# Graph aggregation and expert layer: aggregating from the residual's x rows with a scaled adjacency

**Profile.** How to read it: one execution, slowest core, us unless ns; L and a number is a source line. 1 busy time by engine, 2 the same in 40 slices (tenths; PEclk the granted TensorE clock), 3 DMA queues, 4 the chain that set the end, 5 groups by cost and what they waited for, 6 DMA issues and landing times.

```text
span 986.5 us, 20278 instructions
## 1 busy us (share of the span) xinstructions
PE 863.6 (88%) x4809; PEld 693.6 (70%) x4809; DVE 765.2 (78%) x1836; ACT 661.8 (67%) x1862; POOL 731.7 (74%) x917
## 2 busy tenths in 40 slices
PE   5877888785699998999999998999999989999983
PEld 5655555552588887788888887788778766777763
DVE  3999999996477776677777776698888677878775
ACT  5889898994466666566666666466666466666653
POOL 4899999995777776677777671677777577777673
PEclk9999999997699999999999999999999999999997
DMA  6667667662488888688888876799888888888885
GB/s 200 217 218 249 214 238 239 217 225 93 132 267 267 274 263 263 214 268 272 264 270 262 259 246 232 250 297 322 267 276 285 280 282 275 261 277 277 281 273 148
DMA packets 156086, 244.49 MB, mean 248 GB/s; under 512 B 16097, under 2 KB 123041, under 8 KB 156065
## 3 DMA queue, kind: packets, MB, share of 16 engines
q1 hardware_dynamic: 131488, 177.11, 53.6%
q0 software_dynamic: 24576, 67.14, 23.9%
HBM read 160.30 MB, written 83.89 MB: 248 GB/s over the span
## 4 chain that ended last, share of the span: by engine, by line
PE 24%; POOL 22%; issue 17%; DMA 15%; DVE 12%; ACT 9%; POOLq 1%; ACTq 0%; DVEq 0%; SPq 0%
PE bank L274 16%; DMA work_a<-slot_rows,slot_now 9%; POOL work_a L566 7%; POOL xn L550 6%; PE bank L993 5%; DMA xn<-xn_rows,token_now 4%; DVE bank L909 3%; ACT pos_junk L600 3%; POOL posdot L493 3%; DVE bank L905 3%; ACT xn L619 2%; DVE bank L882 1%; POOL norm L506 1%; POOL seen L520 1%; PE bank L949 1%
## 5 line engine op out<-in xcount | busy, mean ns | idle before, releaser
L566 POOL DMA_INDIRECT work_a<-slot_rows,slot_now x256 | 259.1, 1012 | 117.3 <-issue 76.8
L550 POOL DMA_INDIRECT xn<-xn_rows,token_now x248 | 255.8, 1032 | 86.8 <-issue 78.9
L718 ACT ACTIVATE work_a<-work_a,neigh,tok_now 128x256 f32<-128x256 f32 x128 | 69.5, 590 | 74.3 <-DMA work_a<-slot_rows,slot_now 72.8
L766 DVE TENSOR_SCALAR work_a<-slot_iota,rec 128x512 bf16<-128x512 f16 x256 | 103.6, 465 | 11.9 <-ACT pos_junk L600 11.9
L844 DVE TENSOR_TENSOR work_b<-work_b,bank 128x512 f32<-128x512 f32 x64 | 44.1, 688 | 85.4 <-PE bank L274 47.1
L274 PE MATMUL bank<-xT_hi,w_hi 128*128 128x512 f32 x256 | 107.8, 421 | 0.6 <-issue 0.6
L274 PE MATMUL bank<-sw_hi,h_hi 128*128 128x256 f32 x256 | 83.2, 325 | 26.2 <-DVE res L914 26.0
L274 PE MATMUL bank<-xT_hi,sw_hi 128*128 128x512 f32 x256 | 101.4, 396 | 2.8 <-DVE xT_lo L874 2.8
L274 PE MATMUL bank<-xT_hi,w_lo 128*128 128x512 f32 x256 | 102.1, 399 | 0.0
L274 PE MATMUL bank<-xT_lo,w_hi 128*128 128x512 f32 x256 | 101.0, 395 | 0.0
L274 PE MATMUL bank<-xT_lo,sw_hi 128*128 128x512 f32 x256 | 100.6, 393 | 0.0
(11 more groups left out here) (124 smaller groups left out, 2491.1 us busy)
## 6 DMA issues: line engine op xcount, KB each, us to landing
slot_rows<-x_in SPq DMA_DIRECT2D x64, 512.0 KB
work_a<-in_L_ffn_w_dram SPq DMA_DIRECT2D x192, 128.0 KB, 3.0
x_in<-in_x_dram SPq DMA_DIRECT2D x32, 512.0 KB, 3.8
xn_rows<-xn SPq DMA_DIRECT2D x32, 512.0 KB, 4.6
xn_columns<-work_b SPq DMA_DIRECT2D x32, 512.0 KB, 5.3
xn<-xn_columns SPq DMA_DIRECT2D x32, 512.0 KB, 5.5
work_a<-xn_rows SPq DMA_DIRECT2D x32, 512.0 KB, 7.4
res<-in_x_dram SPq DMA_DIRECT2D x32, 512.0 KB, 7.2
```

Of the source, the lines that this page charges most:

```text
L550: pool.indirect_dma_start(out=rows[q][:, s, :], out_offset=None, in_=xn_dram, in_offset=bass.IndirectOffsetOnAxis(ap=now[:, s:s + 1], axis ...
L566: pool.indirect_dma_start(out=pair_rows[q][:, k, :], out_offset=None, in_=y_dram, in_offset=bass.IndirectOffsetOnAxis(ap=slot_now[q][:, k: ...
L718: act.activation(pair_rows[q][:, TOPK * t, :], pair_rows[q][:, TOPK * t, :], ACT.Identity, bias=neigh[q][:, t:t + 1], scale=tok_now[q][:, ...
L766: dve.tensor_scalar(at_pos[q][:, k, :], slot_iota[:], rec[q][:, k:k + 1], None, ALU.is_equal)\
```

**Starting point.**

- median of 3 runs: 987.48 us (983.44 to 991.06)
- profiled execution: 988.22 us, span 986.5 us
- TensorE: 863.6 us busy, 88%
- VectorE: 765.2 us busy, 78%
- GpSimd: 731.7 us busy, 74%
- ScalarE: 661.8 us busy, 67%
- DMA: 244.49 MB, 248 GB/s over the span

**Task.**

```python
adj, x: W = adj (128 x 128), x (128, 128, 256)
n1 = layernorm(x)                        # over the 256 columns
A = W @ n1 ; C = W @ n1 + b              # per tile
neigh = max over j of relu(A[..., j] + (C - A)[..., i])    # = relu(max_j A[j] + b), one number per row
x = x + neigh
n2 = layernorm(x)                        # equal to n1 but for eps: neigh is constant along the row
routed = top-2 of 64 experts, silu(n2 w1) * (n2 w3) @ w2, weighted by the scores
shared = silu(n2 sw1) * (n2 sw3) @ sw2
out = x + shared + routed
```

**Change tried.** The norms (scale and shift of each row) are kept in SBUF for all groups in the first stage. Since normalising is x times scale plus shift, the aggregation becomes adj times scale on raw x, plus adj times shift. One matmul after the first stage gives all shifts (bias added); in the last stage ScalarE scales the adjacency for each tile, TensorE multiplies it with the x rows, four matmuls of 256 columns in place of two of 512, and the shift is added to the maximum. The x rows in `work_a` then also serve as the residual, so one load takes the place of two, and `res` is only the output's buffer. The aggregation on TensorE moves behind the matmuls of c, and its maximum on VectorE behind the sums of c.

```diff
         gateT = sb("gateT", [P, C, E], F32)
         bias = sb("bias", [P, 1], F32)
         rec_all = sb("rec_all", [P, NG, REC], F32)
+        norm_all = sb("norm_all", [P, NG, 2, G], F32)
+        norm_now = sb2("norm_now", [P, 2, G], F32)
+        adj_scaled = sb2("adj_scaled", [P, G, P], F32)
         tok_all = sb("tok_all", [P, NG, 2, G], F32)
         slot_all = sb("slot_all", [P, NG, K2], U32)
         token_of = sb("token_of", [P, E, S], U32)
...
         x2T = [xn[q][:].rearrange("p t n -> p (t n)") for q in range(2)]
         slot_now = sb2("slot_now", [P, K2], U32)
         tok_now = sb2("tok_now", [P, 2, G], F32)
-        xn_rows = [work_a[q][:, 2816:2816 + G * N].rearrange("p (t n) -> p t n", t=G) for q in range(2)]
+        x_rows = [work_a[q][:, 2816:2816 + G * N].rearrange("p (t n) -> p t n", t=G) for q in range(2)]
         neigh_max = sb2("neigh_max", [P, G], F32)
+        neigh_sum = sb2("neigh_sum", [P, G], F32)
         neigh = sb2("neigh", [P, G], F32)
         s_silu = [work_b[q][:, 0:1024].rearrange("p (s t) -> p s t", s=SH) for q in range(2)]
 
         x2_loaded = sem2("x2_loaded")
-        xn_loaded = sem2("xn_loaded")
+        xr_loaded = sem2("xr_loaded")
+        adj_done = sem2("adj_done")
         gnn_done = sem2("gnn_done")
         gmax_done = sem2("gmax_done")
         neigh_done = sem2("neigh_done")
...
                     if c:
                         store(*c)
 
-                def load_rows(i, q):
-                    row0 = (2 * i + q) * G * D
-                    wait_reuse(sp, gnn_done[q], i, G // 2)
-                    sp.dma_start(xn_rows[q], xn_dram[bass.ds(row0, G * D)].rearrange("(t d) n -> d t n", t=G))\
-                        .then_inc(xn_loaded[q], 16)
-
                 load_up(0, 0)
                 load_up(0, 1)
                 load_down(0, 0)
...
                     wait_reuse(sp, x2T_lo[q], i, 1)
                     sp.dma_start(x2T[q], xnT_dram[2 * i + q]).then_inc(x2_loaded[q], 16)
 
-                def load_residual(i, q):
+                def load_x(i, q):
                     tile0 = (2 * i + q) * G
-                    wait_reuse(sp, out_stored[q], i, 16)
-                    sp.dma_start(res[q][:], x[bass.ds(tile0, G)].rearrange("t d n -> d t n"))\
-                        .then_inc(res_loaded[q], 16)
+                    sp.dma_start(x_rows[q], x[bass.ds(tile0, G)].rearrange("t d n -> d t n"))\
+                        .then_inc(xr_loaded[q], 16)
 
                 def store(i, q):
                     tile0 = (2 * i + q) * G
...
                     sp.dma_start(out[bass.ds(tile0, G)].rearrange("t d n -> d t n"), res[q][:])\
                         .then_inc(out_stored[q], 16)
 
-                sp.wait_ge(sw_hi_done, 2)
-                sp.wait_ge(sw_lo_done, 2)
-                for q in range(2):
-                    sp.wait_ge(xn_stored[q], 16 * (NG // 2))
-                    load_rows(0, q)
-                load_residual(0, 0)
-                load_residual(0, 1)
+                load_x(0, 0)
+                load_x(0, 1)
                 load(1, 0)
                 load(1, 1)
-                load_rows(1, 0)
 
                 def step(c):
                     i, q = c
                     store(i, q)
+                    if not isinstance(i, int) or i + 1 < NG // 2:
+                        load_x(i + 1, q)
                     if not isinstance(i, int) or i + 2 < NG // 2:
                         load(i + 2, q)
-                    if not isinstance(i, int) or 2 * i + q + 3 < NG:
-                        load_rows(i + 1 + q, 1 - q)
-                    if not isinstance(i, int) or i + 1 < NG // 2:
-                        load_residual(i + 1, q)
 
                 run_stages(sp, step, 1, NG // 2, peeled=2)
                 for q in range(2):
...
                         i, q = z
                         pool.wait_ge(mv_done[q], 2 * G * (i + 1))
                         wait_reuse(pool, ln_done[q], i, G)
+                        wait_reuse(pool, norm_saved[q], i, 1)
                         pool.tensor_tensor(var_eps[q][:], mv[q][:, :, 1], eps[:], ALU.add)\
                             .then_inc(norm_step[q], 1)
                         pool.tensor_tensor(neg_mean[q][:], mv[q][:, :, 0], minus_one[:], ALU.mult)\
...
                     if z:
                         i, q = z
                         act.wait_ge(norm_step[q], 4 * (i + 1))
+                        act.activation(norm_all[:, 2 * i + q], norm[q][:], ACT.Copy).then_inc(norm_saved[q], 1)
                         act.wait_ge(x_loaded[q], 16 * (i + 1))
                         wait_reuse(act, xn_stored[q], i, 16)
                         wait_reuse(act, xnT_done[q], i, C)
...
                 run_stages(act, step, 3, E // 2)
 
 
+                act.wait_ge(shift_done, 1)
                 for q in range(2):
                     act.wait_ge(fin_done, 1)
                     act.wait_ge(u_done[q], E // 2)
...
                         for s in range(SH):
                             act.wait_ge(shid_done[q], SH * i + s + 1)
                             act.activation(h_hi[q][:, s], psS[s][1][:], ACT.Copy).then_inc(sh_hi_done[q], 1)
+                    if a:
+                        i, q = a
+                        wait_reuse(act, neigh_done[q], i, 2)
+                        act.activation(norm_now[q][:], norm_all[:, 2 * i + q], ACT.Copy).then_inc(adj_done[q], 1)
+                        wait_reuse(act, gnn_done[q], i, G)
+                        act.wait_ge(adj_done[q], (G + 1) * i + 1)
+                        for t in range(G):
+                            act.activation(adj_scaled[q][:, t, :], adjT[:], ACT.Copy,
+                                           scale=norm_now[q][:, 0, t:t + 1]).then_inc(adj_done[q], 1)
                     if c:
                         i, q = c
                         wait_reuse(act, second_done[q], i, G)
                         act.activation(tok_now[q][:], tok_all[:, 2 * i + q], ACT.Copy).then_inc(tok_set[q], 1)
-                        act.wait_ge(neigh_done[q], i + 1)
+                        act.wait_ge(neigh_done[q], 2 * (i + 1))
                         act.wait_ge(tok_set[q], i + 1)
                         act.wait_ge(pair_gathered[q], 16 * K2 * (i + 1))
                         for j in range(2):
...
                 dve.wait_ge(s_join, 1)
                 dve.tensor_copy(token_of[:].rearrange("p e s -> p s e"),
                                 psW[0][:, 0:S * E].rearrange("p (s e) -> p s e", s=S)).then_inc(tokens_done, 1)
+                dve.wait_ge(s_shift, 1)
+                dve.wait_ge(s_raw, 48)
+                dve.tensor_scalar(norm_all[:, :, 1, :], psP[:, 0:B].rearrange("p (g t) -> p g t", t=G),
+                                  bias[:, 0:1], None, ALU.add).then_inc(shift_done, 1)
 
 
                 for q in range(2):
...
                             dve.wait_ge(su_done[q], SH * i + s + 1)
                             dve.tensor_tensor(psS[s][1][:], s_silu[q][:, s, :], psS[s][1][:], ALU.mult)\
                                 .then_inc(shid_done[q], 1)
-                        for j in range(G // 2):
-                            dve.wait_ge(gnn_done[q], G // 2 * i + j + 1)
-                            dve.reduce_max(neigh_max[q][:, 2 * j:2 * j + 2],
-                                           psA[j][:].rearrange("p (t n) -> p t n", t=2), AX.X)\
-                                .then_inc(gmax_done[q], 1)
                         wait_reuse(dve, sy_done[q], i, 2)
                         for s in range(SH):
                             dve.wait_ge(sh_hi_done[q], SH * i + s + 1)
                             dve.tensor_tensor(h_lo[q][:, s], psS[s][1][:], h_hi[q][:, s].bitcast(F32),
                                               ALU.subtract).then_inc(sh_lo_done[q], 1)
-                        dve.wait_ge(gmax_done[q], G // 2 * (i + 1))
-                        wait_reuse(dve, first_done[q], i, G)
-                        dve.tensor_scalar(neigh[q][:], neigh_max[q][:], bias[:, 0:1], 0.0, ALU.add, ALU.max)\
-                            .then_inc(neigh_done[q], 1)
                     if c:
                         i, q = c
                         for j in range(2):
...
                             dve.tensor_tensor(total, pair_rows[q][:, k0 + 1:k0 + 2 * TOPK:TOPK, :], total, ALU.add)\
                                 .then_inc(mix_done[q], 1)
                             if j == 0:
-                                dve.wait_ge(res_loaded[q], 16 * (i + 1))
+                                dve.wait_ge(xr_loaded[q], 16 * (i + 1))
+                                wait_reuse(dve, out_stored[q], i, 16)
                             dve.wait_ge(mix_done[q], 2 * i + j + 1)
-                            dve.tensor_tensor(res[q][:, 2 * j:2 * j + 2, :], res[q][:, 2 * j:2 * j + 2, :], total,
+                            dve.tensor_tensor(res[q][:, 2 * j:2 * j + 2, :], x_rows[q][:, 2 * j:2 * j + 2, :], total,
```

(50 more changed lines are left out.)

**Estimate beforehand.** A new loop through the shared buffer's reload bounds the last stage, 11.5 us a group plus 0.1 for hops: 13 us more, less 4 for lighter traffic, plus 3 in the first stage, about 12; forecast 999 us, range 970 to 1020.

**Outcome.** Run time went up by 4.2%.

The changed kernel takes 1028.12 us (median of 4 runs, 1026.76 to 1031.9) against 986.42 us before; the ratio is 1.042, interval 1.037 to 1.048. The forecast was 999 us.

A forecast was written before the change was run, and what follows sets the result against it.

The forecast's parts named there:

- a new loop through the reload: Last stage: shared buffer's reload, aggregation, hidden matmuls, scaling and mixing form a loop of 23.0 us for two groups.
- the terms of that loop: Last stage: add/store/load 1.1, landing 5.5, aggregation 2.0, hidden matmuls 5.7, products/rounding 1.3, adjacency 1.6, token copy 0.2, scaling/mixing 5.6 us.
- the step that listed what moved: Last stage: shared buffer's reload waits for the residual two groups earlier; TensorE runs aggregation ahead of next hidden matmuls.
- the credit for lighter traffic: Last stage: one 512 KB load removed, a sixth of the bytes, gives back 4 us.
- the way to the other side: Last stage: reload lands in about 4 us, loop under GpSimd's issue, 10.6 us a group, 970 us; faster 0.28.
- 3 us more in the first stage: First stage: ScalarE gets one small copy a group, some 3 us in all.

**Why the prediction was wrong.**

The measured loss is 42 us (986.42 to 1028.12), all in the last stage. The prediction had 12 us, from one new loop through the reload of the shared buffer. The main cause is another: a chain through ScalarE and VectorE that every group passes once: pair rows scaled, summed, then the maximum of the aggregation, the low part of x, the products, the rounding, the scaling of the adjacency, and the next pair rows. The change lengthened it at two places, by the maximum and neighbour sum, some 2 us a group moved on VectorE behind the sums, and by the scaled adjacency, 1.5 us on ScalarE. With the x rows reloaded early (as soon as the aggregation has read them, the residual loaded apart) it took 12.2 us a group and the kernel 1013.0 us; with the maximum also put back ahead of the low part of the hidden values (and the aggregation ahead of the last matmuls, which alone changed nothing, 1012.6 us), one turn took 10.2 us, 10.5 on average, and the kernel 967.4 us, with the scaling still there; with the new order kept and the scaling left out in its place (and the load of the residual), the kernel took 972.9 us. So with the early reload either lengthening alone left the kernel no slower than before; the two together cost 26 us. The rest, 15 us, is the late reload of the shared buffer: 1028.1 us with it, 1013.0 us without. The split depends on what else is there: with the scaling left out, the late reload costs 23 us (995.9 against 972.9 us).

Point by point:

- **Right: slower, and a new loop through the reload.** The prediction said that one buffer for aggregation and residual makes TensorE wait for x. The trace shows the wait, 55.9 us before the aggregation, and a loop of 25.3 us for two groups. With its measured terms this loop by itself would have given (12.65 - 11.2) x 32 = 46 us, near the whole loss; that would have been luck as to the cause, since 26 of the 42 us stayed when the early reload opened the loop.
- **Mis-sized: the terms of that loop.** Landing was put at 5.5 us, the median of the load of the transposed rows before; the two loads that the new one replaces had 7.4 and 7.2 us in the same page of the profile. It measured 7.0 (892.35 to 899.33), behind a store issued 0.6 us earlier and beside the gathers; which of these makes it so long was not tried. The Trainium skill, page "DMA: Bandwidth & Descriptors", section "Queues, rings and completion order", says that each DMA engine consumes descriptors in ring order; the trace fits: the store landed after 3.2 us, the x rows behind it after 6.9. The aggregation was put at 2.0 us; from its start to the next hidden matmul it took 3.0 (899.33 to 902.37), at a granted clock of 0.50 behind the wait of 3.5 us. These two are 2.5 us too little; the other terms were 0.2 us too much, which makes the 2.3 us between 23.0 and 25.3.
- **Failed: the step that listed what moved.** It followed the aggregation on TensorE and not its maximum on VectorE, which it so put at nothing, and it did not ask what else passes once per group. With the early reload, the maximum and the neighbour sum in their old place gave 46 us (1013.0 to 967.4). The scaling was counted once in two groups, 1.6 us in 23; taken out it gave 32 us with the late reload (995.9 us) and 40 us with the early one (972.9 us), 1.0 and 1.25 us a group over 32 groups. Before, the maximum ran while ScalarE rounded and cost the chain at most some 0.4 us in one turn and nothing in the next, which waited 4.95 us for gathers.
- **Failed: the credit for lighter traffic, 4 us,** and the way to the other side that rested on it. With the early reload, the kernel took 1013.0 us with the residual's own load and 1012.9 us without: the saved sixth of the bytes bought nothing where the chain binds, though the DMA share from 640 to 940 us fell from 0.83 to 0.70. (The load is one of four besides the gathers, not of five as the prediction counted; the sixth is right, since the gathers of a group, 1 MB, are two more of 512 KB.)
- **Not borne out: 3 us more in the first stage.** The small copies are there, 32 of about 0.2 us, but the gathers of the last stage began 7.1 us sooner than before, at 611.7 us, and in none of the other traces with these copies later than 617.8, against 618.8 before.

The changed order is no slip that could be undone alone. With the shared buffer kept and both orders put back the kernel took 1131.3 us, since then every group's last matmuls stand behind a reload. So of the two orders tried, the shared buffer, which saved one load, goes only with the one that puts the maximum into the chain; with two loads the same arithmetic in the old order beat the kernel before, 967.4 against 984.9 us. Why it beats it by that much was not tried. The traces show ScalarE waiting 58.1 us for gathers in the kernel before and 8.3 us in that one, from 640 to 940 us, and turns of 8.7 and 14.0 us before (pair rows begin at 856.54, 865.24 and 879.28), where that one has an even 10.2.

**What to carry to other kernels.**

In a pipeline of engines that work in order, write down the chain that is passed once per step through all of them, and for each moved instruction ask whether it ran while a neighbour worked: here some 2 us of VectorE's work moved out of such a shade cost 46 us over 32 groups, 1.4 us a group, once the neighbour had its own new 1.5 us in the chain. Saving a load by sharing a buffer ties its reload to the last reader: price the wait that this adds, and the reordering that comes with it, before the bytes. Where two loops lie close together (here 24.4 and 25.3 us for two groups), taking one away shows only the distance to the next, so test them together.

**What the runs showed that was not expected.**

- Added work made a kernel no slower when it stood in another engine's shade: with the adjacency scaled in the old order ScalarE had some 1.5 us a group more than before, and the kernel took 967.4 us against 984.9.
- An idle gap of 3.54 us on TensorE cost more than itself: the eight matmul instructions behind it ran at a granted clock of 0.50 and took 3.40 us, where those of the next group took 1.99, and they stand in the loop.
- The DMA share reached 0.94 and 299 GB/s in the fastest kernel's window from 640 to 940 us, where the kernel before had 0.89 and 282 GB/s; ScalarE still waited for gathers only 8.3 us there.
